# Token-to-landmark scores of a Nyström attention from 32-row array tiles on one Trainium2 core

## The chip, the cores and the metric

The kernel runs on one core of a Trainium2 chip. The metric is the device time of one execution in microseconds (us); the number for a kernel is the median of its runs. All matrix products are in float32. TensorE makes each of them in two passes, so one product in the program shows as two weight loads (engine PEld) and two matmuls (PE) in the trace. VectorE is DVE there, ScalarE is ACT, GpSimd is POOL, and the queue of SyncE is SP.

## The reference, cut to what matters

The program is a block of four stages, each added to its input after a layer norm: a causal linear attention, a mixture of experts, a Nyström attention, and the same mixture of experts again. There are 4 batches of 1024 tokens and a model width of 256. The change is in the Nyström attention, with 16 heads of width 16 and 64 landmarks:

```python
q_l = q.reshape(b, h, m, l, dh).mean(axis=3)
k_l = k.reshape(b, h, m, l, dh).mean(axis=3)
sim1 = jnp.einsum('bhid,bhjd->bhij', q, k_l)
sim2 = jnp.einsum('bhid,bhjd->bhij', q_l, k_l)
sim3 = jnp.einsum('bhid,bhjd->bhij', q_l, k)
attn1 = jax.nn.softmax(sim1, axis=-1)
attn2 = jax.nn.softmax(sim2, axis=-1)
attn3 = jax.nn.softmax(sim3, axis=-1)
attn2_inv = _moore_penrose_pinv(attn2, PINV_ITERS)
out = attn1 @ (attn2_inv @ (attn3 @ v))
```

The change is in `sim1`, the scores of every token against the 64 landmarks of its batch in each head: 1024 x 64 scores for 16 heads, each a sum over only 16 products.

## The kernel before, in words

`build_program` (L1751) runs four functions one after the other: `linear_attention`, `experts`, `nystrom_attention` (L1080) and `experts` again. Each writes one instruction list per engine, with semaphores between the engines that are all written out by hand; an engine takes its list strictly in order. The order of the stages is given by `batches` (L1185), which each engine runs with its own `project`, `pairs`, `inverse` and `rows`.

In the Nyström attention a batch passes through three parts. `pairs` makes the landmark scores and `attn3 @ v`, a pair of heads at a time. `inverse` makes the six iterations of the pseudo-inverse, with 64-row products; the projections of the next batch are woven into it. `rows` goes over the batch's eight tiles of 128 tokens (steps 0 to 7); the three steps that drain this pipeline are woven into the next batch's `pairs` (`tail`, L1189).

In step t of `rows` the engines do this, in this order:

- TensorE: the scores of tile t (L1526), the transposes of the attention output of tile t-2 (L1533), eight transposes of the exponentials of tile t-1 (L1541), the output projection of tile t-2 (L1547), transposes for the router of tile t-3 (L1554), the eight products `o` of tile t-1 with the landmark values (L1562), the router logits of tile t-3 (L1571).
- VectorE: for each half of the scores the row max (L1702) and the subtraction (L1706); then the copy of half of the transposed exponentials (L1712), the residual and the statistics of tile t-2 (L1716 to L1592), the softmax division of tile t-1 (L1725, L1728), the normalised tile t-2 (L1735) and the logits (L1739).
- ScalarE: the exponential of the first half (L1373), the copy of the transposed output (L1380), the exponential of the second half, the copy of the other half of the transposed exponentials (L1386), the copy for the router (L1391).

The scores of a tile are two products. Each takes 128 rows of `qT` (8 heads x 16) as the stationary operand and 512 columns of `k_blk`, in which a head's rows are kept in that head's 64 columns and are zero elsewhere (built by POOL at L1274). So 7/8 of each product are multiplications by zero. Product `half` goes to PSUM bank `half` and increments `s1_psum`; VectorE starts on bank 0 when the first of them has landed (L1701).

The product for `half` waits (L1525) until VectorE has subtracted the scores that stood in that bank, those of the step before. In step 0 the scores wait for the last results of `inverse`.

The first attention of the program has products of another shape at L363: 32 rows of `phi` against 256 columns, row tiles 2(g%2) and 2(g%2)+1 at a time into the banks `b_s[0]` and `b_s[1]`. Before the second such group (g odd) TensorE waits for the first group's semaphores `s_half` (L359).

Of the kernel before, what the change touches and what calls it, by code (L numbers as in the profile page):

```python
# [15 lines left out]
P = 128  # L16
# [43 lines left out]
def at_least(eng, sem, count):  # L60

    if isinstance(count, int) and count <= 0:
        return
    eng.wait_ge(sem, count)
# [1015 lines left out]
def nystrom_attention(nc, core, wqkT, wvT, woT, bqk, bv, bo, rwT, rb):  # L1080
# [11 lines left out]
    KD, BT = 2, 8  # L1092
    NB = NT // BT
    PR = 8
    ITERS = 6
    SIM1, SIM2, SIM3 = 1.0 / 64, 1.0 / 1024, 1.0 / 64
    with ExitStack() as stack:
# [53 lines left out]
                 "q_moved q_blk_ready k_blk_ready s2_psum s2_chain s2_shifted e2_ready k_ready kT_psum kT_ready "  # L1151
                 "s3_psum s3_chain neg3_ready e3_ready e3T_psum e3Ta_ready e3Tb_ready b3_psum b3_chain w_ready "
                 "xa_psum xb_psum xa_read xb_read ya_psum yb_psum ya_read yb_read "
                 "s1_psum s1_chain s1_shifted e1_ready e1T_psum e1Ta_ready e1Tb_ready o_psum o_chain o_ready oT_psum oT_ready "
                 "y_psum x_chain r_rstd xr_ready xr_kept xrT_psum xrT_ready logits_psum logits_read").split()
        S = {name: B.sem("n_" + name) for name in names if name != "xr_kept"}
        S["xr_kept"] = core.xn_kept[1]
# [78 lines left out]
        with nc.Block() as block:  # L1236
# [18 lines left out]
            @block.gpsimd  # L1255
            def _(pool):

                pool.memset(z_blk[:, :, :], 0.0).then_inc(S["made"], 1)
                pool.wait_ge(S["made"], 1)
                pool.memset(z_blk[TOP, :, 16:17], 1.0).then_inc(S["made"], 1)  # L1260
                pool.memset(z_blk[LOW, :, 33:34], 1.0).then_inc(S["made"], 1)

                def project(b, t, stage):
                    if stage == "stats":
                        pool.wait_ge(S["ln_chain"], 3 * (BT * b + t) + 3)
                        pool.tensor_tensor(rstd[:, :], mv[:, 1:2], core.minus_half[:, :], ALU.pow).then_inc(S["rstd_ready"], 1)

                def pairs(b, step):
                    if step == 2:
                        pool.wait_ge(S["sums_ready"], 2 * BT * b + 2 * BT)  # L1270

                        at_least(pool, S["s1_psum"], 2 * BT * b)
                        for k in range(KD):
                            ins = pool.tensor_tensor(k_blk[:, k, :, :], k_sum[:, k:k + 1, :].to_broadcast([P, 8, 64]),  # L1274
                                                     cst[:, C_HEAD8:C_HEAD8 + 8].unsqueeze(2).to_broadcast([P, 8, 64]), ALU.mult)
                        ins.then_inc(S["k_blk_ready"], 1)
                        pool.tensor_copy(qT[:, :, :], q_next[:, :, :]).then_inc(S["q_moved"], 1)

                def inverse(b, n, what, group):

                    tile, odd = divmod(3 * (n + 1) + what - 3, 2)
                    if group == 1 and not odd and 0 <= tile < BT and b > 0:
                        send(BT * (b - 1) + tile)

                def rows(b, step):
                    if 0 <= step - 2 < BT:
                        i = BT * b + step - 2
                        pool.wait_ge(S["x_chain"], 5 * i + 5)
                        pool.tensor_tensor(rstd2[:, :], mv2[:, 1:2], core.minus_half[:, :], ALU.pow).then_inc(S["r_rstd"], 1)
                        pool.wait_ge(S["xr_ready"], i + 1)  # L1290
                        if step == 2 and b >= 2:

                            routing.wait_scattered(pool, b - 2)
                        pool.tensor_copy(xn_all[:, i % (2 * BT), 0:256], xr[:, step % 2, :]).then_inc(S["xr_kept"], 1)

                def send(i):
                    pool.wait_ge(S["xr_kept"], i + 1)
                    routing.scatter(pool, i)

                batches(pool, project, pairs, inverse, rows)  # L1300
                for i in range(NT - BT, NT):
                    send(i)
                for g in (NB - 2, NB - 1):
                    routing.wait_scattered(pool, g)
# [92 lines left out]
            def _(pe):  # L1397
# [117 lines left out]
                def rows(b, step):  # L1515
                    if step < BT:
                        i = BT * b + step
                        if step == 0:
                            pe.wait_ge(S["q_moved"], b + 1)
                            pe.wait_ge(S["k_blk_ready"], b + 1)  # L1520
                            for ab in "ab":
                                pe.wait_ge(S["y%s_read" % ab], Y_PER * (b + 1))
                        for half in range(2):

                            at_least(pe, S["s1_shifted"], 2 * BT * b + max(2 * step + half - 1, 0))  # L1525
                            pe.matmul(bank[half][:, :], qT[:, half, P * step:P * step + P], k_blk[:, half, :, :],  # L1526
                                      start=True, stop=True).then_inc(S["s1_psum"], 1)
                    if 0 <= step - 2 < BT:
                        i, u = BT * b + step - 2, step % 2
                        pe.wait_ge(S["o_ready"], i + 1)  # L1530
                        at_least(pe, S["x_chain"], 5 * BT * b + max(5 * (step - 3) + 1, 0))
                        for k in range(KD):
                            ins = pe.transpose(bank[5][:, P * k:P * k + P], o[:, u, P * k:P * k + P], ident)  # L1533
                        ins.then_inc(S["oT_psum"], 1)
                    if 0 <= step - 1 < BT:
                        i, u = BT * b + step - 1, (step - 1) % 2
                        pe.wait_ge(S["e1_ready"], 2 * i + 2)
                        for c in range(2):
                            at_least(pe, S["e1T%s_ready" % "ab"[c]], i)
                            for pr in range(4 * c, 4 * c + 4):  # L1540
                                ins = pe.transpose(bank[2 + c][:, P * (pr % 4):P * (pr % 4) + P], e1[:, u, 2 * pr:2 * pr + 2, :], ident)  # L1541
                            ins.then_inc(S["e1T_psum"], 1)
                    if 0 <= step - 2 < BT:
                        i = BT * b + step - 2
                        pe.wait_ge(S["oT_ready"], i + 1)
                        for k in range(KD):
                            ins = pe.matmul(bank[5][:, 256:512], oT[:, k, :], wo[:, k, :], start=(k == 0), stop=(k == KD - 1))  # L1547
                        ins.then_inc(S["y_psum"], 1)
                    if 0 <= step - 3 < BT:
                        i, u = BT * b + step - 3, (step - 3) % 2  # L1550
                        pe.wait_ge(S["xr_ready"], i + 1)
                        at_least(pe, S["logits_read"], i)
                        for k in range(KD):
                            ins = pe.transpose(bank[6][:, P * k:P * k + P], xr[:, u, P * k:P * k + P], ident)  # L1554
                        ins.then_inc(S["xrT_psum"], 1)
                    if 0 <= step - 1 < BT:
                        i, u = BT * b + step - 1, (step - 1) % 2
                        at_least(pe, S["o_ready"], i)
                        for pr in range(PR):
                            if pr % 4 == 0:  # L1560
                                pe.wait_ge(S["e1T%s_ready" % "ab"[pr // 4]], i + 1)
                            ins = pe.matmul(bank[4][:, 34 * pr:34 * pr + 34], e1T[:, pr, :], z_blk[:, pr, :], start=True, stop=True)  # L1562
                        ins.then_inc(S["o_psum"], 1)

                    if 0 <= step - 3 < BT - 1 or (step - 3 == BT - 1 and isinstance(b, int) and b == NB - 1):
                        row_logits(BT * b + step - 3)
# [11 lines left out]
            def _(dve):  # L1578
# [117 lines left out]
                def rows(b, step):  # L1696
                    if step < BT:
                        for half in range(2):
                            n = 2 * (BT * b + step) + half
                            s_ps = bank[half][:, :].rearrange("p (h j) -> p h j", h=8)  # L1700
                            dve.wait_ge(S["s1_psum"], n + 1)  # L1701
                            dve.tensor_reduce(max1[:, half, :], s_ps, AX_X, ALU.max).then_inc(S["s1_chain"], 1)  # L1702
                            dve.wait_ge(S["s1_chain"], n + 1)

                            at_least(dve, S["e1_ready"], 2 * BT * b + max(2 * step + half - 1, 0))
                            dve.tensor_tensor(s1[:, half, :, :], s_ps, max1[:, half, :].unsqueeze(2).to_broadcast([P, 8, 64]),  # L1706
                                              ALU.subtract).then_inc(S["s1_shifted"], 1)
# [116 lines left out]
```

## Time and profile before

| | us |
|---|---|
| median of 3 runs | 2407.66 |
| lowest and highest run | 2403.08, 2422.68 |
| the profiled execution, its own time | 2412.61 |
| span of the profiled execution (first to last instruction) | 2410.8 |
| TensorE matmul busy | 2069.9 |
| VectorE busy | 1337.5 |
| ScalarE busy | 807.8 |
| POOL busy | 917.7 |

The profile is one execution. Times in its rows are counted from the start of the span. A row of the timeline gives the start, the time until the last of the merged instructions ends, the engine, the line, what is written and read, the shape and the number of instructions; in brackets stands how long the engine was idle before and what ended that. The windows give, for a stretch, its length, then the busy time and number of instructions of PE, PEld, DVE, ACT and POOL, the granted TensorE clock as a share of full speed, the busy share of the DMA engines and GB/s.

### The profile page before, as it was taken

How to read it: one execution, taken by the hardware profiler on the slowest of the kernel's cores; microseconds unless marked ns; L12 is line 12 of the kernel's file. 1: busy time of each engine (PE TensorE's matmuls, PEld its weight loads, DVE VectorE, ACT ScalarE, POOL GpSimd, SP SyncE). 2: the span in 40 equal slices, each digit the busy share in tenths (PEclk: the TensorE clock that was granted, in tenths of full speed). 3: DMA queues.
4: the chain of work that ended last, by engine and by line, in shares of the span. 5: the costliest groups of instructions: out<-in, count | busy, mean ns of one | idle time of the engine just before them, and what ended most of it. 6: DMA issues, size and time to landing. Idle time of an engine off the chain costs nothing. (4 is left out here: it accounts for less than half of the span.)

```text
span 2410.8 us, 42820 instructions
## 1 busy us (share of the span) xinstructions
PE 2069.9 (86%) x16520; PEld 1848.1 (77%) x16520; DVE 1337.5 (55%) x2972; ACT 807.8 (34%) x1456; POOL 917.7 (38%) x663
## 2 busy tenths in 40 slices
PE   6999999749889989884998998988864899988987
PEld 5887878549889889874776876866754899888987
DVE  3676767425555555543467666566562554654553
ACT  1222222134344334432232333323223434443442
POOL 1222333345555556551001111211214555664654
PEclk8999999669999999997899999999986999998998
DMA  9300001134344344323000000000103434432432
GB/s 371 149 10 24 32 30 35 44 108 117 82 116 100 88 107 104 98 28 127 1 2 18 17 22 18 29 19 10 38 23 105 118 94 104 116 100 79 116 89 22
DMA packets 108520, 175.43 MB, mean 73 GB/s; under 512 B 13776, under 2 KB 89040, under 8 KB 106320
## 3 DMA queue, kind: packets, MB, share of 16 engines
q1 hardware_dynamic: 79184, 135.32, 16.2%
q0 software_dynamic: 29184, 38.03, 8.6%
q8 instruction: 102, 1.67, 0.3%
q14 instruction: 50, 0.41, 0.1%
HBM read 104.31 MB, written 69.01 MB: 72 GB/s over the span
## 5 line engine op out<-in xcount | busy, mean ns | idle before, releaser
L1060 DVE TENSOR_TENSOR f_e_hT_low<-f_e_h,f_e_hT_high 128x640 fp32r<-128x640 f32 x128 | 202.6, 1595 | 96.5 <-ACT f_e_hT_high L1013 94.6
L1060 DVE TENSOR_TENSOR g_e_hT_low<-g_e_h,g_e_hT_high 128x640 fp32r<-128x640 f32 x128 | 202.6, 1595 | 96.1 <-ACT g_e_hT_high L1013 94.2
L977 PE MATMUL psum<-f_e_w_high,f_e_hT_high 128*128 128x256 f32 x640 | 195.5, 305 | 55.4 <-DVE f_e_hT_low L1060 51.9
L977 PE MATMUL psum<-g_e_w_high,g_e_hT_high 128*128 128x256 f32 x640 | 195.9, 306 | 54.1 <-DVE g_e_hT_low L1060 50.6
L978 PE MATMUL psum<-g_e_w_low,g_e_hT_high 128*128 128x256 f32 x640 | 190.6, 298 | 0.0
L979 PE MATMUL psum<-g_e_w_high,g_e_hT_low 128*128 128x256 f32 x640 | 190.4, 298 | 0.0
L978 PE MATMUL psum<-f_e_w_low,f_e_hT_high 128*128 128x256 f32 x640 | 190.1, 297 | 0.0
L979 PE MATMUL psum<-f_e_w_high,f_e_hT_low 128*128 128x256 f32 x640 | 189.6, 296 | 0.0
L977 PEld LDWEIGHTS psum<-f_e_w_high,f_e_hT_high 128*128 128x128 f32 x640 | 131.8, 206 | 64.3 <-DVE f_e_hT_low L1060 57.5
L977 PEld LDWEIGHTS psum<-g_e_w_high,g_e_hT_high 128*128 128x128 f32 x640 | 132.0, 206 | 63.3 <-DVE g_e_hT_low L1060 56.4
L962 PE MATMUL psum<-f_e_tokT_high,f_e_w_high 128*128 128x320 f32 x512 | 162.9, 318 | 1.5 <-DVE f_e_tokT_low L1036 1.5
L962 PE MATMUL psum<-g_e_tokT_high,g_e_w_high 128*128 128x320 f32 x512 | 162.9, 318 | 1.5 <-issue 1.5
L964 PE MATMUL psum<-g_e_tokT_high,g_e_w_low 128*128 128x320 f32 x512 | 158.9, 310 | 0.0
L964 PE MATMUL psum<-f_e_tokT_high,f_e_w_low 128*128 128x320 f32 x512 | 158.9, 310 | 0.0
L963 PE MATMUL psum<-f_e_tokT_low,f_e_w_high 128*128 128x320 f32 x512 | 158.8, 310 | 0.0
L963 PE MATMUL psum<-g_e_tokT_low,g_e_w_high 128*128 128x320 f32 x512 | 158.8, 310 | 0.0
L903 POOL TENSOR_TENSOR f_e_w_low<-expert_w,f_e_w_high 128x2048 fp32r<-128x2048 f32 x16 | 73.6, 4598 | 197.7 <-ACT f_e_w_high L1003 197.7
L903 POOL TENSOR_TENSOR g_e_w_low<-expert_w,g_e_w_high 128x2048 fp32r<-128x2048 f32 x16 | 73.5, 4595 | 197.6 <-ACT g_e_w_high L1003 197.6
L915 POOL DMA_INDIRECT out<-g_e_y,g_e_row_at x80 | 131.1, 1638 | 30.3 <-issue 20.1
L915 POOL DMA_INDIRECT x_middle<-f_e_y,f_e_row_at x80 | 131.0, 1638 | 30.2 <-issue 20.0
L380 PEld LDWEIGHTS psum<-a_vaug,a_sc 128*128 128x128 f32 x1024 | 129.1, 197 | 15.8 <-issue 10.9
L978 PEld LDWEIGHTS psum<-g_e_w_low,g_e_hT_high 128*128 128x128 f32 x640 | 132.7, 207 | 0.0
(275 smaller groups left out, 5434.6 us busy)
## 6 DMA issues: line engine op xcount, KB each, us to landing
expert_w<-in_w SPq DMA_DIRECT2D x64, 1024.0 KB, 5.4
slots_dram<-a_zero SPq DMA_DIRECT2D x2, 10400.0 KB, 47.0
f_e_tok<-slots_dram SPq DMA_DIRECT2D x16, 650.0 KB, 6.7
g_e_tok<-slots_dram SPq DMA_DIRECT2D x16, 650.0 KB, 6.5
x_tokens<-in_x SPq DMA_DIRECT2D x4, 1024.0 KB, 10.5
x_middle<-x_tokens SPq DMA_DIRECT2D x8, 512.0 KB, 2.9
x_tokens<-x_middle SPq DMA_DIRECT2D x4, 1024.0 KB, 9.3
out<-x_tokens SPq DMA_DIRECT2D x8, 512.0 KB, 2.9
```

The lines of the kernel that those rows point to most:

```text
L380: ins = pe.matmul(b_o[:, 17 * h:17 * h + 17], sc[:, 4 * g + j, :], vaug[:, q, h, :], start=False, stop=(h == NH - 1), skip_group_check=True)
L903: pool.tensor_tensor(w2_low[:, :, :], w2b[:, :, :], w2_high[:, :, :].bitcast(F32), ALU.subtract).then_inc(w2_split, 1)
L915: pool.indirect_dma_start(out=target[:, :], out_offset=bass.IndirectOffsetOnAxis(ap=row_at[:, v, t:t + 1], axis=0), in_=y[:, v, t, :], in_ ...
L962: pe.matmul(out, high, tokT_high[:, v, k, s], start=(k == 0), stop=False)
L963: pe.matmul(out, high, tokT_low[:, v, k, s], start=False, stop=False)
L964: ins = pe.matmul(out, low, tokT_high[:, v, k, s], start=False, stop=(k == KD - 1))
L977: pe.matmul(out, high, w2_high[:, c, :], start=(c == 0), stop=False)
L978: pe.matmul(out, high, w2_low[:, c, :], start=False, stop=False)
L979: ins = pe.matmul(out, low, w2_high[:, c, :], start=False, stop=(c == KF - 1))
L1060: dve.tensor_tensor(hT_low[:, c, :], h[:, c % RING, :], hT_high[:, c, :].bitcast(F32), ALU.subtract).then_inc(h_split, 1)
```

## The change

The scores of a tile become eight products. Each takes 32 rows (two heads of 16), a quarter of the array's rows, against the 128 columns of these two heads. The row tile r = 2j + n and the half give the place: bank n, columns 256 j + 128 half. First come the four products of the row tiles 0 and 1 (j = 0), then TensorE waits until they have landed in both banks (`s1a_half`, `s1b_half`), then the four of the row tiles 2 and 3, the last of each bank incrementing `s1a_psum` or `s1b_psum`. Both waits for VectorE's subtractions of the step before now stand ahead of the first product. VectorE's work and POOL's block-masked keys are what they were; the heads stand in another order in the banks, so the `o` products take their landmark values in another order.

```diff
-                        for half in range(2):
-
-                            at_least(pe, S["s1_shifted"], 2 * BT * b + max(2 * step + half - 1, 0))
-                            pe.matmul(bank[half][:, :], qT[:, half, P * step:P * step + P], k_blk[:, half, :, :],
-                                      start=True, stop=True).then_inc(S["s1_psum"], 1)
+                        for n in range(2):
+                            at_least(pe, S["s1_shifted"], 2 * BT * b + max(2 * step + n - 1, 0))
+                        for j in range(2):
+                            if j == 1:
+                                for ab in "ab":
+                                    pe.wait_ge(S[f"s1{ab}_half"], i + 1)
+                            for half in range(2):
+                                for n in range(2):
+                                    r, at = 2 * j + n, 256 * j + 128 * half
+                                    rows32 = slice(32 * r, 32 * r + 32)
+                                    ins = pe.matmul(bank[n][:, at:at + 128], qT[rows32, half, P * step:P * step + P],
+                                                    k_blk[rows32, half, 2 * r:2 * r + 2, :], start=True, stop=True)
+                                    if half == 1:
+                                        ins.then_inc(S["s1%s_%s" % ("ab"[n], ("half", "psum")[j])], 1)
...
-                        for pr in range(PR):
-                            if pr % 4 == 0:
-                                pe.wait_ge(S["e1T%s_ready" % "ab"[pr // 4]], i + 1)
-                            ins = pe.matmul(bank[4][:, 34 * pr:34 * pr + 34], e1T[:, pr, :], z_blk[:, pr, :], start=True, stop=True)
+                        for place in range(PR):
+                            n, j, half = place // 4, place // 2 % 2, place % 2
+                            pr = 4 * half + 2 * j + n
+                            if place % 4 == 0:
+                                pe.wait_ge(S["e1T%s_ready" % "ab"[place // 4]], i + 1)
+                            ins = pe.matmul(bank[4][:, 34 * pr:34 * pr + 34], e1T[:, place, :], z_blk[:, pr, :], start=True, stop=True)
...
-                            dve.wait_ge(S["s1_psum"], n + 1)
+                            dve.wait_ge(S["s1%s_psum" % "ab"[half]], BT * b + step + 1)
...
-                        at_least(pool, S["s1_psum"], 2 * BT * b)
+                        for ab in "ab":
+                            at_least(pool, S[f"s1{ab}_psum"], BT * b)
```

## Rows read from the trace of the kernel before

**Rows 1.** the page: busy time of each engine

```profile
PE 2069.9 (86%) x16520; PEld 1848.1 (77%) x16520; DVE 1337.5 (55%) x2972; ACT 807.8 (34%) x1456; POOL 917.7 (38%) x663
```

**Rows 2.** windows: one step of the token loop; us, busy (instructions), clock

```profile
1272.21:1279.61 7.40, 6.63 (x42) 5.03 (x42) 5.95 (x17) 2.30 (x5) 0.94 (x2) 1.00 0.00 0
```

**Rows 3.** timeline of that step: start us, us, engine, line [idle before <-releaser]

```profile
1272.21 0.30 PEld L1526 LDWEIGHTS psum<-n_k_blk,n_qT 128*128 128x128 f32 x2
...
1273.38 0.69 DVE L1702 TENSOR_REDUCE n_max<-psum 128x8 f32<-128x512 f32 x1 [0.27 <-PE psum L1526]
...
1274.03 0.38 PE L1533 MATMUL psum<-const,n_o 128*128 128x128 f32 x2
...
1275.43 0.69 DVE L1706 TENSOR_TENSOR n_s<-psum,n_max 128x512 f32<-128x512 f32 x1
...
1275.78 1.13 PE L1547 MATMUL psum<-n_wo,n_oT 128*128 128x256 f32 x4 [0.49 <-ACT n_oT L1380]
...
1276.15 0.63 ACT L1373 ACTIVATE n_e<-n_s 128x512 f32<-128x512 f32 x1 [0.42 <-DVE n_s L1706]
...
1276.69 0.58 ACT L1386 ACTIVATE n_e1T<-psum 128x512 f32<-128x512 f32 x1
...
1277.41 1.94 PE L1562 MATMUL psum<-n_z_blk,n_e1T 128*128 128x34 f32 x16 [0.28 <-ACT n_e1T L1386]
...
1279.61 0.30 PEld L1526 LDWEIGHTS psum<-n_k_blk,n_qT 128*128 128x128 f32 x2
```

**Rows 4.** timeline of the first three steps of batch 0

```profile
1247.20 0.30 PEld L1526 LDWEIGHTS psum<-n_k_blk,n_qT 128*128 128x128 f32 x2 [0.72 <-issue]
...
1248.36 0.69 DVE L1702 TENSOR_REDUCE n_max<-psum 128x8 f32<-128x512 f32 x1 [1.83 <-PE psum L1526]
1249.09 0.69 DVE L1706 TENSOR_TENSOR n_s<-psum,n_max 128x512 f32<-128x512 f32 x1
...
1249.84 0.30 PEld L1526 LDWEIGHTS psum<-n_k_blk,n_qT 128*128 128x128 f32 x2 [1.48 <-DVE n_s L1706]
...
1252.12 1.04 PE L1541 MATMUL psum<-const,n_e 128*128 128x128 f32 x8
...
1253.06 0.69 DVE L1706 TENSOR_TENSOR n_s<-psum,n_max 128x512 f32<-128x512 f32 x1
...
1255.09 1.97 PE L1562 MATMUL psum<-n_z_blk,n_e1T 128*128 128x34 f32 x16 [1.93 <-ACT n_e1T L1386]
```

**Rows 5.** timeline of the first attention, its first 32-row products, PE then PEld

```profile
27.18 0.70 PE L363 MATMUL psum<-a_qm,a_phi 32*128 32x256 f32 x4 [2.12 <-POOL a_qm L277]
...
28.88 3.47 PE L413 MATMUL psum<-a_xlnT,a_wqk 128*128 128x128 f32 x16
...
28.04 0.33 PEld L363 LDWEIGHTS psum<-a_qm,a_phi 32*128 32x128 f32 x4 [0.56 <-PE psum L363]
```

**Rows 6.** timeline of the first attention: 32-row products between full ones, PEld

```profile
310.48 0.97 PEld L380 LDWEIGHTS psum<-a_vaug,a_sc 128*128 128x128 f32 x8 [0.33 <-issue]
311.48 0.30 PEld L363 LDWEIGHTS psum<-a_qm,a_phi 32*128 32x128 f32 x4
312.11 0.19 PEld L443 LDWEIGHTS psum<-a_wo,a_oT 128*128 128x128 f32 x1 [0.33 <-issue]
```

**Rows 7.** timeline of the first attention: sixteen passes, PE

```profile
305.20 2.05 PE L413 MATMUL psum<-a_xlnT,a_wqk 128*128 128x128 f32 x16
```

**Rows 8.** windows around grants below full; us, busy (instructions), clock

```profile
1614.93:1622.98 8.05, 8.05 (x42) 5.84 (x42) 6.15 (x17) 2.51 (x5) 0.94 (x2) 0.79 0.07 23
...
1256.87:1264.80 7.93, 7.39 (x36) 4.93 (x36) 5.67 (x14) 2.13 (x4) 0.42 (x1) 0.78 0.00 0
28.47:31.88 3.41, 3.41 (x18) 3.00 (x15) 1.61 (x3) 0.00 (x0) 0.00 (x0) 0.50 1.03 430
38.70:48.94 10.24, 10.24 (x44) 8.28 (x43) 4.14 (x13) 1.32 (x4) 0.55 (x1) 0.50 1.01 423
1247.20:1301.80 54.60, 47.84 (x257) 33.69 (x258) 41.19 (x102) 16.86 (x34) 4.72 (x10) 0.94 0.03 10
```

More of the change, by code:

```diff
@@ L1153, in nystrom_attention @@
                  "xa_psum xb_psum xa_read xb_read ya_psum yb_psum ya_read yb_read "
-                 "s1_psum s1_chain s1_shifted e1_ready e1T_psum e1Ta_ready e1Tb_ready o_psum o_chain o_ready oT_psum oT_ready "
+                 "s1a_psum s1b_psum s1a_half s1b_half s1_chain s1_shifted e1_ready e1T_psum e1Ta_ready e1Tb_ready o_psum o_chain o_ready oT_psum oT_ready "
                  "y_psum x_chain r_rstd xr_ready xr_kept xrT_psum xrT_ready logits_psum logits_read").split()
```

## The prediction

> **What bounds the kernel now.** I read the page first, then one step of the token loop by its windows, then that step's timeline, then the first steps of a batch, and last the places where 32-row products already run. The page [rows 1] shows TensorE busy for 86% of 2410.8 us; the profiled execution took 2412.61 us, 4.95 above the median of the runs (2407.66). This share does not answer whether a cheaper score product shortens anything, so the question goes to the stretch that holds it: `rows`, eight steps in each of four batches, 32 in all.
>
> A steady step lasts 7.40 us, with TensorE busy 6.63 and VectorE 5.95 of it [rows 2]. Neither is full. What closes the loop is a chain through three engines [rows 3]. The scores' first weight load is at 1272.21. VectorE starts its first max at 1273.38, 1.17 later: it waits for bank 0 alone, the first of two products. Four VectorE operations (max, subtract, max, subtract) run back to back to 1276.12, 2.74 in all; the second product is long done when they come to it. Then ScalarE's second exponential (1276.15) and, queued behind it, the copy L1386 (1276.69 to 1277.27), which releases TensorE's `o` products at 1277.41. These and four short passes for the logits follow without a gap, and the next scores load at 1279.61. So 1.17 + 2.74 + 1.29 + 2.20 = 7.40. TensorE has slack in it: it waits 0.50 for L1380 ahead of L1547 and 0.28 ahead of `o`. VectorE has nothing else ready while it waits for a score.
>
> The reader is to see that the loop contains not the time TensorE spends on scores, but the time from their first load to the moment when **VectorE may read bank 0**.
>
> **The change part by part.** *One product group.* Removed per step: two products of 128 rows by 512 columns, each two passes (four in 1.72: 1.83 from the first load to the transposes at 1274.03 [rows 3], less a first load of 0.11). Added: eight products of 32 rows by 128 columns, again two passes each, in two groups of four. In a group the row tiles 0 and 1 (then 2 and 3) go to banks 0 and 1, so two run at a time, and each row tile streams 2 x 2 x 128 columns. The first attention has the same load: there a row tile streams 2 x 256 columns, two tiles at a time, and the four passes last 0.70 from first load to last result [rows 5]. I take 0.70 for a group.
>
> *The wait between the groups.* The second group waits for the first group's results, on TensorE itself. In the first tile of the first attention nothing stands between two such groups: the first ends at 27.88, the next load is at 28.04 [rows 5]. That is 0.16. All of the step's later TensorE work (transposes, L1547, `o`) is queued behind this wait.
>
> *Going over to 32-row tiles.* Eight full loads from 310.48 end at 311.45, the last began 0.19 earlier, and at their spacing of 0.11 the next was due at 311.37; the 32-row load came at 311.48 [rows 6]. So 0.11 more.
>
> *Hand-over.* Each bank now gets its last quarter in the second group, so VectorE can start only when everything is done: 0.11 + 0.70 + 0.16 + 0.70 + 0.03 (from one engine's end to the next one's start, as 1276.12 to 1276.15) = 1.70, against 1.17. That is **+0.53 a step**. Both ends: were the passes to run one by one at 0.11, a group would take four spacings more, 1.14, and the hand-over 0.11 + 1.14 + 0.16 + 1.14 + 0.03 = 2.58 (+1.41); were all four row tiles to run at once without a wait it would be 0.11 + 0.70 + 0.03 = 0.84 (-0.33). I take +0.53, since rows 5 show both the pairing and the wait.
>
> *What TensorE saves.* Before, the transposes behind the scores start 1.83 after the first score load. After: 0.11 + 0.70 + 0.16 + 0.63, the last being a group and the way back to full tiles (311.48 to 312.11) [rows 6]; 1.60 in all. The 0.23 saved lies ahead of L1547's wait for ScalarE, which itself comes 0.53 later, so I cost it at nothing.
>
> *Steps 2 to 7* of a batch: 6 x 4 x 0.53 = 12.7 us.
>
> *Steps 0 and 1.* Before, the product into bank 0 for step 1 is loaded at 1249.84, right after VectorE's first subtract of step 0 (ends 1249.78), and VectorE goes through both steps without a gap: from 1247.20 to 1253.75, 6.55 [rows 4]. After, scores wait for both subtracts of the step before, and VectorE has nothing to do meanwhile. Step 0: 0.70 + 0.16 + 0.70 + 0.03 = 1.59 (a change of tiling was there already, from the 64-row products ahead), and 2.74 on VectorE: 4.33. Then 0.06 to the load, 1.59 and 2.74: 8.72. That is 2.17 a batch, 8.7 us. In steps 2 to 7 this stricter wait is free: the subtracts ended more than 3 us earlier.
>
> *Costed at nothing:* the other order of the `o` products (the same sixteen passes, the first eight still on the first copy), the two semaphores that POOL waits for instead of one (scores that ended long before), the renamed waits of VectorE.
>
> *The clock.* In a batch's 54.6 us the granted clock averages 0.94 [rows 8], two stretches of 3.41 us at 0.5, that is 1.2 instead of 2.4 GHz. One comes where TensorE had waited 1.93 us for L1386 ahead of the first `o` [rows 4]; step 2 then takes 7.93 instead of 6.96 (7.40 less the 0.44 of logits that it has not yet), so 0.97. The other falls in a later step, as one of 8.05, so 0.65 [rows 8]. After the change TensorE stands idle from 1.56 to 4.39 on the count above, 2.8 us between step 0's scores and step 1's. The scores of step 1 and the transposes behind them (1.04 [rows 4]) are over at 4.39 + 1.6 + 1.0 = 7.0, and the first `o` comes 1.34 after the last subtract, as before, at 10.06: 3.0 idle instead of 1.93. At the start of the kernel the clock fell right after a few such 32-row products with idle time around them: sixteen passes took 3.47 instead of 2.05 in a stretch granted 0.50 [rows 5, 7, 8]. I expect a lower clock already at step 1's scores and at the first `o`: 0.85 for the scores (just over half of 1.59 again) and 1.4 for `o` (3.47 - 2.05 for sixteen passes), 2.25 a batch beyond today's; and one more later step at 0.65. That is 2.9 a batch, 11.6 us; bounds 0 and twice that, 23.
>
> *Sum:* 12.7 + 8.7 + 11.6 = 33.0 us on 2412.6, so 2445.6 for a profiled execution; against the median, 2407.7 + 33 = **2441 us**, 1.4% slower. By the bounds of the clock: 2429 to 2452.
>
> **The rivals.** *The clock costs nothing new.* Then 21.4 us remain: 2429. For it: in a steady step TensorE's 6.63 us of work shrink by 0.23 only. Against: the long waits of steps 0 and 1, which are where it falls today.
>
> *The clock stays at half through the steps.* TensorE's part of the loop (1.70 and 2.20) stretches by 3.47/2.05, 1.7: 2.9 + 2.74 + 1.29 + 3.7 = 10.6, or +3.2 a step; 24 x 3.2 + 8.7 + 9 = 95, so 2503. For it: bursts and waits alternate. And in the first tiles of the kernel, with their 32-row products, the grant stayed at 0.50 for 10.24 us on end [rows 8]. Against: in `rows` of today each low stretch was a single one. The Trainium skill (TensorE: Matmul & The Clock Gate, HAM oscillation) describes just such a kernel, where each short burst of products meets a cold clock again.
>
> *Not slower: all row tiles at once.* If TensorE overlapped the second group with the first, the hand-over would be 0.84, and steps 2 to 7 would gain 24 x 0.33 = 7.9; steps 0 and 1 would still lose (0.73 + 2.74 + 0.06 + 0.73 + 2.74 - 6.55 = 0.45) x 4 = 1.8. That gives 2402, level with before. It decides where the hand-over comes below 1.17. Against: the second group's wait, which stands in the code, and the 0.16 of rows 5. The Trainium skill (same page, Part 3: Packing small matmuls) measured 3.07 times for four 32-row tiles; by it alone the 1.72 of four passes would become 0.56, an estimate from that page. No row here shows four at once.
>
> *The pairs do not overlap:* the change does not do what it says. Then +1.41 x 24 = 33.8, and for steps 0 and 1 twice 2.47 instead of 1.59 on 8.72, so 3.93 x 4 = 15.7: 2457 with today's clock. Against: rows 5, where four passes of 256 columns take 0.70.
>
> **How the numbers follow.** Forecast 0.58, clock unchanged 0.22, clock at half 0.09, all tiles at once 0.06, no overlap 0.05. The range 2412 to 2464 leaves out most of the half-clock case, the case of 2402 and the tails. A measurement of this kernel can tell about 1% (24 us) from no change, so the limit lies at 2432. Below it lie most of the unchanged clock (0.13), some of the forecast (0.12) and 2402 (0.05): 0.30 within 1%. Faster by over 1% needs 24 us, more than any case gives: 0.02. Slower: 0.68.
>
> **What would show it.** Right: VectorE's first max 1.7 us after a step's first score load, and starting with both banks done; two row tiles starting together and a gap of 0.16 between the groups; steps of 7.93 at full clock; 8.7 from step 0's first load to step 1's last subtract; more low grants in each batch's first 15 us. Wrong: a hand-over at 1.2 or below, steps of 7.40, or a TensorE that is still busy when the copy L1386 ends.

## The result and the profile after

The changed kernel takes 2509.97 us (median), against 2415.17 for the kernel before in the same comparison: ratio 1.040, 95% interval 1.031 to 1.048. It is slower by 4.0%. Ratios, here and below, leave out executions that ran in a slower state (one of four of each kernel here), and a profiled or single execution below may be in either state. Forecast were 2441 and a range up to 2464, so the sign was right and the size far too small.

Two lines of the page after; TensorE is busy for longer, though the change was to take work from it:

```profile
span 2499.6 us, 43651 instructions
...
PE 2145.0 (86%) x16904; PEld 1939.9 (78%) x16904; DVE 1337.8 (54%) x2972; ACT 809.1 (32%) x1456; POOL 918.2 (37%) x663
```

First a step of the token loop at full clock, in the timeline of the kernel after (start us, us, engine, line, [idle before <-releaser]; L1534 are the scores, L1714 and L1718 VectorE's max and subtract, L1574 the `o` products):

```profile
1461.94 0.52 PEld L1534 LDWEIGHTS psum<-n_k_blk,n_qT 32*128 32x128 f32 x8
1461.95 0.71 PE L1534 MATMUL psum<-n_k_blk,n_qT 32*128 32x128 f32 x8
...
1462.81 0.55 PEld L1534 LDWEIGHTS psum<-n_k_blk,n_qT 32*128 32x128 f32 x8 [0.35 <-PE psum L1534]
1462.85 0.71 PE L1534 MATMUL psum<-n_k_blk,n_qT 32*128 32x128 f32 x8 [0.18 <-PE psum L1534]
...
1463.56 0.69 DVE L1714 TENSOR_REDUCE n_max<-psum 128x8 f32<-128x512 f32 x1 [0.47 <-PE psum L1534]
...
1465.61 0.69 DVE L1718 TENSOR_TENSOR n_s<-psum,n_max 128x512 f32<-128x512 f32 x1
...
1465.96 1.13 PE L1557 MATMUL psum<-n_wo,n_oT 128*128 128x256 f32 x4 [1.16 <-ACT n_oT L1381]
...
1466.33 0.63 ACT L1374 ACTIVATE n_e<-n_s 128x512 f32<-128x512 f32 x1 [0.42 <-DVE n_s L1718]
...
1466.87 0.58 ACT L1387 ACTIVATE n_e1T<-psum 128x512 f32<-128x512 f32 x1
...
1467.59 1.95 PE L1574 MATMUL psum<-n_z_blk,n_e1T 128*128 128x34 f32 x16 [0.28 <-ACT n_e1T L1387]
...
1469.89 0.52 PEld L1534 LDWEIGHTS psum<-n_k_blk,n_qT 32*128 32x128 f32 x8
```

This answers to [rows 3]. From the first score load (1461.94) the second group is loaded 0.87 later, and VectorE's first max comes at 1463.56, 1.62 after the load instead of 1.17. From there the chain is the old one: 2.74 to the end of the last subtract (1466.30), then ScalarE, then `o` at 1467.59 after the same wait of 0.28. From `o` to the next score load it is 2.30 instead of 2.20, as the change to 32-row tiles now stands ahead of that load. TensorE's wait ahead of L1557 has grown from 0.49 to 1.16: there lies the time that it saved. The period is 7.95 instead of 7.40.

Now this step and two of batch 0, each from first max to first max, in windows (length, busy time and instructions of PE, PEld, DVE, ACT, POOL, then the granted clock):

```profile
1463.56:1471.51 7.95, 6.33 (x53) 5.42 (x54) 5.95 (x17) 2.31 (x5) 0.95 (x2) 1.00 0.00 0
1276.10:1287.65 11.55, 11.29 (x54) 9.89 (x54) 5.95 (x16) 2.40 (x5) 0.95 (x2) 0.50 0.01 1
1287.65:1296.44 8.79, 8.52 (x53) 7.30 (x54) 5.95 (x16) 2.40 (x5) 0.95 (x2) 0.69 0.00 0
```

The same work lasts 7.95 at a granted clock of 1.00, 11.55 at 0.50 and 8.79 at 0.69. TensorE is busy 6.33 us of the first and 11.29 of the second. That is where the time went. The four token loops, each from the first max of step 0 to the last subtract of step 7, with their sum, after:

```profile
1252.31:1319.53 67.22, 60.34 (x322) 51.88 (x323) 38.94 (x95) 15.64 (x31) 4.73 (x10) 0.59 0.03 9
1440.22:1501.49 61.27, 50.10 (x322) 42.86 (x323) 38.94 (x95) 15.35 (x31) 4.75 (x10) 0.75 0.03 9
1625.45:1695.01 69.56, 62.67 (x323) 54.18 (x323) 38.94 (x95) 15.64 (x31) 4.75 (x10) 0.56 0.03 8
1792.01:1861.60 69.59, 62.73 (x321) 54.21 (x322) 38.95 (x95) 15.64 (x31) 4.75 (x10) 0.55 0.03 8
sum 267.64, PE 235.84 PEld 203.13 DVE 155.77 ACT 62.29 POOL 18.98; mean PE 58.96 PEld 50.78 DVE 38.94 ACT 15.57 POOL 4.75
```

and before (batches 0 and 3 and the sum of all four):

```profile
1248.36:1299.29 50.93, 44.52 (x240) 31.16 (x239) 39.01 (x95) 15.47 (x31) 4.72 (x10) 0.93 0.03 11
...
1726.60:1777.38 50.78, 44.38 (x240) 31.47 (x239) 39.08 (x95) 15.46 (x31) 4.74 (x10) 0.93 0.03 11
sum 203.73, PE 178.02 PEld 125.20 DVE 156.22 ACT 61.83 POOL 18.94; mean PE 44.50 PEld 31.30 DVE 39.06 ACT 15.46 POOL 4.73
```

The four loops grow from 203.7 to 267.6 us, by 63.9, and the granted clock in them falls from 0.93 to between 0.55 and 0.75. The spans of the two profiled executions differ by 88.8. Of the other 24.9, 3.9 lie ahead of the first max, where both kernels do the same, 16.4 between the loops and 4.6 behind the last. The first varies by far more from run to run for one kernel, as the repeats below show; so the experiments are judged by the loops. The 16.4 between the loops do not vary so; the repeats come back to them.

The first steps of batch 0 after, which answer to [rows 4]:

```profile
1250.70 0.55 PEld L1534 LDWEIGHTS psum<-n_k_blk,n_qT 32*128 32x128 f32 x8 [0.73 <-issue]
...
1252.31 0.69 DVE L1714 TENSOR_REDUCE n_max<-psum 128x8 f32<-128x512 f32 x1 [2.29 <-PE psum L1534]
...
1254.36 0.69 DVE L1718 TENSOR_TENSOR n_s<-psum,n_max 128x512 f32<-128x512 f32 x1
...
1255.16 0.96 PEld L1534 LDWEIGHTS psum<-n_k_blk,n_qT 32*128 32x128 f32 x8 [3.04 <-DVE n_s L1718]
...
1257.80 0.69 DVE L1714 TENSOR_REDUCE n_max<-psum 128x8 f32<-128x512 f32 x1 [2.75 <-PE psum L1534]
...
1261.88 3.63 PE L1574 MATMUL psum<-n_z_blk,n_e1T 128*128 128x34 f32 x16 [2.18 <-ACT n_e1T L1387]
...
1280.80 3.47 PE L1574 MATMUL psum<-n_z_blk,n_e1T 128*128 128x34 f32 x16
```

Step 1's scores (1255.16) wait for step 0's last subtract (1254.36 + 0.69). They hand over after 2.64 (1257.80) instead of 1.61 in step 0, and the first `o` takes 3.63 instead of 1.97: the clock is already at half (0.50 from 1257.80 to 1264.00). The last row shows another `o`, of a later step, at 3.47: the low clock does not stay behind in the opening.

### The profile page after: what moved, and what is told of

It reads as the page before. It is cut to its first block and busy times, and to the rows that moved or that the text cites. A ratio compares the mean times of both kernels' runs of the same rounds, so it can differ in the third digit from the quotient of the medians.

```text
span 2499.6 us, 43651 instructions
## 1 busy us (share of the span) xinstructions
PE 2145.0 (86%) x16904; PEld 1939.9 (78%) x16904; DVE 1337.8 (54%) x2972; ACT 809.1 (32%) x1456; POOL 918.2 (37%) x663
## 5 line engine op out<-in xcount | busy, mean ns | idle before, releaser
L1290 POOL TENSOR_TENSOR n_rstd<-n_mv,minus_half 128x1 f32<-128x1 f32 x32 | 17.6, 551 | 317.0 <-DVE n_mv L1604 317.0
```

## The experiments

Theory 1: the loop lengthens by the later hand-over (about 21 us), and the rest is TensorE's clock, low because the 32-row scores leave most of the array's rows out. Theory 2: the clock falls because TensorE waits longer. Theory 3: 32-row products are slower in themselves. In all kernels a filling product is one whose result nobody reads, into bank 7, which is free in the loop. Loops are shown as above: a batch's length, busy times, granted clock; then the sum of four.

**Filling TensorE's waits.** The changed kernel with

```diff
+                def fill(n):
+                    for _ in range(n):
+                        pe.matmul(bank[7][:, :], ident, k_blk[:, 0, :, :], start=True, stop=True)
...
+                        if step == 0:
+                            fill(3)
...
+                        if step < BT:
+                            fill(3 if step == 1 else 1)
```

the first behind the scores, the second behind the transposes of the exponentials.

> The changed kernel with full-array products put into TensorE's waits, whose results nobody reads: three after the scores of step 0, three behind the transposes of step 1, one behind those of every later step (each 0.86 us at full clock). Theory 1 (the loss beyond 21 us is TensorE's clock, low because the 32-row scores leave most of the array out): the granted clock in the token loop returns to 0.9 or more, steps to 7.95, the kernel to about 2425 (2415 to 2440). Theory 2 (the clock falls because TensorE waits longer in every step): the same, since the waits are filled. Theory 3 (not the clock; 32-row products or the change of tiling are slower in themselves): no gain or a loss, 2500 or more.

```profile
1251.44:1306.48 55.04, 51.43 (x344) 39.75 (x345) 39.03 (x95) 15.33 (x31) 4.72 (x10) 0.92 0.03 11
...
1754.10:1811.21 57.11, 53.19 (x346) 39.45 (x347) 39.05 (x95) 15.33 (x31) 4.74 (x10) 0.90 0.03 10
sum 224.33, PE 209.18 PEld 158.34 DVE 156.14 ACT 61.33 POOL 18.93; mean PE 52.29 PEld 39.58 DVE 39.04 ACT 15.33 POOL 4.73
```

Ratio to before 1.009 (1.002 to 1.016). With more work for TensorE the kernel is 3% faster than the changed one. The loops come to 224.3, 20.6 over before, where the hand-over and the stricter wait were worked out as 21.4; the clock is at 0.90 to 0.92, nearly that of before, and most later steps take 7.95. Theory 3 falls. The filling takes back 43.3 us of the loops' growth, and the clock comes back with it; but theories 1 and 2 still say the same.

**The waits alone, and the 32 rows alone.** The kernel before in two versions. In the first VectorE waits for both full products:

```diff
-                            dve.wait_ge(S["s1_psum"], n + 1)
+                            dve.wait_ge(S["s1_psum"], 2 * (BT * b + step) + 2)
...
+                        for half in range(2):
+                            at_least(pe, S["s1_shifted"], 2 * BT * b + max(2 * step + half - 1, 0))
                         for half in range(2):
-                            at_least(pe, S["s1_shifted"], 2 * BT * b + max(2 * step + half - 1, 0))
```

> The kernel before, with its two full products, but VectorE starts only when both are there, and TensorE starts them only after both subtractions of the step before. Hand-over 2.02 instead of 1.17: 24 x 0.85 = 20.4, steps 0 and 1 by 3.0 a batch = 12: 32 us by the waits alone, so about 2440. Theory 1: the clock in the loop stays near 0.9, the kernel at 2435 to 2455. Theory 2: the clock falls as in the changed kernel (0.55 to 0.76), the kernel comes to 2490 or more. Theory 3: 2440.

```profile
1273.32:1336.02 62.70, 46.85 (x238) 34.46 (x239) 38.98 (x95) 15.26 (x31) 4.72 (x10) 0.89 0.03 9
...
1799.79:1867.81 68.02, 52.81 (x238) 36.87 (x239) 39.00 (x95) 15.26 (x31) 4.74 (x10) 0.79 0.03 8
sum 257.07, PE 197.95 PEld 141.94 DVE 155.96 ACT 61.01 POOL 18.93; mean PE 49.49 PEld 35.48 DVE 38.99 ACT 15.25 POOL 4.73
...
1305.18:1313.44 8.26, 6.63 (x42) 5.03 (x41) 5.96 (x16) 2.30 (x5) 0.94 (x2) 1.00 0.01 2
```

In the second the waits stay, and the operands are cut to 32 rows, so the products over the other 96 rows are left out:

```diff
-                            pe.matmul(bank[half][:, :], qT[:, half, P * step:P * step + P], k_blk[:, half, :, :],
+                            pe.matmul(bank[half][:, :], qT[0:32, half, P * step:P * step + P], k_blk[0:32, half, :, :],
```

> The kernel before with its two products of 512 columns cut to rows 0 to 31 of the stationary and moving operands; it leaves out the products over the other 96 rows, so only two of each half's eight heads get scores. Waits, columns and the time of the products stay as before but for the change of tiling (0.1 a step). Theory 1: the clock in the loop falls much as in the changed kernel, below 0.85, the kernel to 2440 or more. Theory 2: the clock stays at 0.93, 2410 to 2415. Theory 3: the steps are longer at full clock.

```profile
1242.54:1303.37 60.83, 59.29 (x235) 41.80 (x234) 40.03 (x94) 16.08 (x31) 4.72 (x10) 0.66 0.03 9
...
1771.97:1827.90 55.93, 53.05 (x235) 36.97 (x234) 39.60 (x94) 15.67 (x31) 4.74 (x10) 0.76 0.03 10
sum 241.71, PE 234.32 PEld 165.15 DVE 159.63 ACT 63.80 POOL 18.94; mean PE 58.58 PEld 41.29 DVE 39.91 ACT 15.95 POOL 4.73
...
1801.86:1809.36 7.50, 6.88 (x41) 5.00 (x40) 5.96 (x17) 2.30 (x5) 0.95 (x3) 1.00 0.00 1
```

Ratios 1.034 (1.020 to 1.047) and 1.023 (1.012 to 1.034). In the profiled execution of the first, 25 us of its loss lie ahead of the first max (1273.32 instead of 1248.36), where nothing was changed; the loops decide. Neither theory had all of it. With the waits alone, steps at full clock take 8.26 (last row of its fence), as worked out, and the loops should have come to 203.7 + 32 = 236; they came to 257.1, with the clock at 0.79 to 0.89. So longer waits also lower the clock, which theory 1 had not expected. With 32 rows alone a step at full clock takes 7.50, hardly longer than before, and TensorE is busy 234 of 241.7 us; yet the clock is at 0.64 to 0.76 and the loops are 38 us longer. The changed kernel has both, the longest loops and, but for one batch at 0.75, the lowest clock of the four. The two runs at full clock also part the theories: TensorE stands idle for 1.63 us of a step with the waits alone (8.26 less 6.63) and for 1.62 in the changed kernel (7.95 less 6.33), yet the first had 0.79 to 0.89 and the second 0.55 to 0.75.

**Filling with 32 rows.** The filled kernel, with

```diff
-                        pe.matmul(bank[7][:, :], ident, k_blk[:, 0, :, :], start=True, stop=True)
+                        pe.matmul(bank[7][:, :], ident[0:32, :], k_blk[0:32, 0, :, :], start=True, stop=True)
```

> The filled kernel with each filling product cut to 32 rows: as many instructions and columns in the same waits, a quarter of the array's rows. If TensorE's clock follows how long it is at work, the loops come to 224 to 232, as with full products. If it follows how much of the array the products take, the filling does little: 245 to 285 (each product also brings two changes of tiling), granted clock in the loops below 0.8.

```profile
1270.81:1358.23 87.42, 85.76 (x342) 64.33 (x342) 38.98 (x95) 15.62 (x31) 4.72 (x10) 0.51 0.02 7
...
sum 349.91, PE 344.39 PEld 258.61 DVE 155.94 ACT 62.50 POOL 18.92; mean PE 86.10 PEld 64.65 DVE 38.99 ACT 15.62 POOL 4.73
...
1315.29:1328.69 13.40, 13.21 (x55) 10.39 (x56) 5.95 (x17) 2.40 (x5) 0.94 (x2) 0.50 0.00 0
```

One execution: 2618.9 us. TensorE is busy in 344 of 350 us, more than in any other kernel here, and the clock is at 0.50 to 0.51 through all four loops; a step takes 13.40 (last row). The same waits filled with 128 rows gave 0.90 to 0.92. Theory 2 in its plain form, that waiting TensorE is all that lowers the clock, falls. The added changes of tiling are in these 13.4 as well; the clock is read beside them. Changes of tiling in the scores alone are not the cause, as the filled kernel has them at 0.90 to 0.92. What it is about 32-row products stays open: the cut to 32 rows here, and in the kernel with 32 rows alone, also leaves three quarters of the columns of `k_blk` zero, and here it adds changes of tiling, and no run parts these from the number of rows.

**Where in the loop.** The filled kernel with the filling in steps 2 to 7 alone, `fill(0)`, `fill(0 if step == 1 else 1)`, and in steps 0 and 1 alone, `fill(3)`, `fill(3 if step == 1 else 0)`. They ran once each, 2469.0 and 2506.4 us:

> The changed kernel with filling products in steps 2 to 7 alone. The excess of the changed kernel's four token loops over the filled ones is 267.6 - 224.3 = 43. If the opening steps have their own share: they keep the half clock (steps 0 and 1 take 5.5 and 10.3), the later ones 7.95 to 8.6, and the loops come to 235 to 250. If only the steady steps matter: 225 to 230.

```profile
1264.10:1322.70 58.60, 50.54 (x332) 41.67 (x333) 38.99 (x95) 15.34 (x31) 4.72 (x10) 0.81 0.03 10
...
sum 236.06, PE 203.81 PEld 167.20 DVE 155.88 ACT 61.46 POOL 18.93; mean PE 50.95 PEld 41.80 DVE 38.97 ACT 15.37 POOL 4.73
```

> The changed kernel with filling products in steps 0 and 1 alone: step 0 takes 4.5, step 1 7.6 to 8; the later ones fall to half clock again and again, 8.8 to 11.6, and the loops come to 240 to 260. If a good opening keeps the clock up by itself: 225 to 232.

```profile
1268.20:1331.74 63.54, 61.16 (x334) 49.96 (x335) 38.94 (x95) 15.63 (x31) 4.72 (x10) 0.68 0.03 9
...
sum 257.18, PE 243.11 PEld 196.85 DVE 155.82 ACT 62.32 POOL 18.93; mean PE 60.78 PEld 49.21 DVE 38.96 ACT 15.58 POOL 4.73
```

Against the filled kernel's 224.3, leaving the opening unfilled costs 11.7 us (2.9 a batch) and leaving the later steps unfilled 32.9 (8.2 a batch); together 44.6, against 43.3 for the changed kernel. With the later steps unfilled, three of the four batches go over to steps of 11.55 at 0.50 and 8.8 at 0.69 by turns, as in the changed kernel.

**No wait between groups.** The changed kernel with 64-row tiles, upper rows to bank 0 and lower rows to bank 1:

```diff
+                        for half in range(2):
+                            for n in range(2):
+                                rows64 = slice(64 * n, 64 * n + 64)
+                                ins = pe.matmul(bank[n][:, 256 * half:256 * half + 256], qT[rows64, half, P * step:P * step + P],
+                                                k_blk[rows64, half, 4 * n:4 * n + 4, :], start=True, stop=True)
+                                if half == 1:
+                                    ins.then_inc(S["s1%s_psum" % "ab"[n]], 1)
...
-                            pr = 4 * half + 2 * j + n
+                            pr = 4 * half + 2 * n + k
```

with the loop over `j` and its waits gone.

> The changed kernel with 64-row tiles: four products of 64 rows by 256 columns, upper rows to bank 0 and lower rows to bank 1, so that two run at once and no group has to wait for another. Hand-over 0.11 + 0.11 + 0.85 + 0.16 + 0.03 = 1.26, steps 7.50 at full clock, step 1 later by 1.4 a batch through the stricter wait: 8 us by the waits, 2415. Theory 1: the scores use half of the array's rows at a time twice over, the clock falls now and then: 2415 to 2460, between the two kernels. Theory 2: the waits are nearly those of before: 2415 to 2420. Theory 3: between the two.

```profile
1295.15:1352.57 57.42, 46.01 (x266) 37.81 (x267) 38.98 (x95) 15.34 (x31) 4.72 (x10) 0.79 0.03 10
...
1811.41:1869.12 57.71, 46.99 (x266) 38.52 (x267) 38.99 (x95) 15.24 (x31) 4.74 (x10) 0.76 0.03 10
sum 230.94, PE 187.12 PEld 153.41 DVE 155.93 ACT 61.04 POOL 18.95; mean PE 46.78 PEld 38.35 DVE 38.98 ACT 15.26 POOL 4.74
```

> The 64-row tiles with the same filling products as in the first filled kernel. It joins both terms. If hand-over and granted clock are all there is: steps of 7.50 at full clock, step 1 later by 1.3, so the four token loops (first max to last subtract of a batch, summed) take 203.7 + 2.4 + 5.2 = 211 (207 to 216) with a granted clock of 0.9 or more; the ratio to before about 1.003. If row tiles cost something else, 220 or more.

```profile
1270.80:1322.29 51.49, 47.90 (x290) 34.84 (x291) 38.96 (x95) 15.36 (x31) 4.73 (x10) 0.97 0.03 11
...
sum 207.28, PE 192.77 PEld 140.05 DVE 155.82 ACT 61.41 POOL 19.00; mean PE 48.19 PEld 35.01 DVE 38.96 ACT 15.35 POOL 4.75
...
1289.04:1296.54 7.50, 6.89 (x47) 5.30 (x48) 5.95 (x17) 2.31 (x5) 1.34 (x3) 1.00 0.01 2
```

Ratios 1.012 (0.997 to 1.026) without and 1.005 (0.999 to 1.012) with the filling. A step at full clock takes 7.50 in both, as worked out. Unfilled, the clock is at 0.76 to 0.79 and the loops at 230.9, between the two kernels. Filled, they come to 207.3, at the low end of the 207 to 216 expected: the sum of 211 went by the clock of before, and the first batch here had 0.97. The Trainium skill (TensorEngine Tiling (Array Packing), Restrictions and Gotchas) says that row tiles running at once belong in different PSUM banks. This kernel keeps to that without a wait, since a row tile never leaves its bank.

**The kernel before, filled:** two products behind the transposes of step 1, one of 256 columns in the later steps.

> The kernel before with filling products: two behind the transposes of step 1, one of 256 columns behind those of each later step, into the waits that stand there (1.93 and 0.5 us). If today's two low stretches a batch (0.97 and 0.65 us) come from these waits, the four token loops fall from 203.7 to about 198 (196 to 202) and the granted clock in them rises from 0.93 to 0.97 or more; the kernel at 0.997 of before, less than can be measured. If the clock does not follow TensorE's waits here: 203 to 206.

```profile
1295.02:1343.98 48.96, 45.95 (x256) 32.12 (x255) 38.77 (x95) 15.26 (x31) 4.72 (x10) 1.00 0.03 12
...
sum 199.02, PE 187.28 PEld 130.83 DVE 155.55 ACT 61.45 POOL 18.93; mean PE 46.82 PEld 32.71 DVE 38.89 ACT 15.36 POOL 4.73
```

The loops fall to 199.0, with the clock at 0.93 to 1.00, so the two low stretches a batch [rows 8] hang on those waits, in the batches at 1.00 altogether. The kernel's ratio is 1.003 (0.998 to 1.008): no difference that can be measured, and no version here beats the kernel before.

**Repeats.** The two kernels once more, one execution each (2474.2 and 2533.3 us), sums of the four loops, before and then after:

> The kernel before once more, unchanged: four token loops of 203.7 us at first, 202 to 207 expected; the time from the start to the first max, 1248.4 at first, and the rest between and behind the loops may differ by tens of us.

```profile
sum 205.12, PE 179.68 PEld 126.07 DVE 156.34 ACT 61.60 POOL 18.94; mean PE 44.92 PEld 31.52 DVE 39.09 ACT 15.40 POOL 4.74
```

> The changed kernel once more, unchanged, for how far its four token loops repeat: 267.6 us at first, 255 to 280 expected (which steps fall to half clock depends on where they lie).

```profile
sum 264.71, PE 230.25 PEld 198.49 DVE 155.96 ACT 62.02 POOL 18.93; mean PE 57.56 PEld 49.62 DVE 38.99 ACT 15.51 POOL 4.73
```

The loops repeat: 205.1 beside 203.7, and 264.7 beside 267.6. The time ahead of them does not: in the second execution of the kernel before the first max came at 1302.8 us instead of 1248.4, with nothing changed. Between the loops the changed kernel is longer both times: 341.7 and 344.9 us against 325.3 and 330.2, so about 15 of the 16.4 us came again. The low clock may carry over there: in the first executions the 10.5 us behind the second loop were granted 0.68 after (1501.49 to 1512.00) and 1.00 before (1466.87 to 1477.40). No run tests it, and the kernel before, filled, also took 337.3 there.

## Why the prediction was wrong

- *What bounds the loop* held. The chain of four terms is the same after; its first, the time to VectorE's first max, has grown by 0.45 and its last by 0.10.
- *Hand-over.* Forecast +0.53 a step; the period at full clock went from 7.40 to 7.95, +0.55. The 0.11 for the change of tiling belongs ahead of the first load, where 0.10 was measured, and not into the hand-over, which took 1.62 and not 1.70; the sum is the same. The group takes 0.71 (0.70 forecast; 1.14 would be passes one by one), and the second group's load comes 0.15 behind the first group's end (0.16 forecast). The rivals "no overlap" and "all tiles at once" fall with that.
- *Steps 0 and 1, and the sum at full clock.* 21.4 forecast; the filled kernel, with a clock little below that of before, shows 20.6.
- *What TensorE saves* was rightly costed at nothing for the chain. For the clock the longer idle time of a step (1.62 us instead of 0.77) was costed at nothing too; the kernel with the waits alone, idle for 1.63, lost 21 us beyond its chain.
- *The clock in the opening.* 2.25 a batch forecast, 2.9 measured with the filling taken from the opening alone. Step 1's hand-over lost 1.03 (0.85 forecast), the first `o` 1.66 (1.4).
- *The clock in the later steps* is the term that failed: "one more later step at 0.65", 2.6 us in all. Measured are 32.9 for the four batches. I took the price of a low stretch from the kernel before, where a step falls once and the next is at full clock. After the change a step that falls is followed by others, in three of the four batches by turns 11.55 at 0.50 and 8.8 at 0.69. The rival "clock at half through the steps", with 0.09, gave +3.2 for each step and 2503; the measured steps lie on both sides of its 10.6. That its time is close is luck: it puts 95 us into the loops, which grew by 64. Its chance was too small, because I weighed TensorE's busy time (6.63 us less 0.23) and not that the products are on 32 rows, although rows 8 show 10.24 us at 0.50, with TensorE busy throughout, in the tiles with 32-row products.
- *The Trainium skill* (TensorE: Matmul & The Clock Gate, HAM oscillation) tells of bursts that meet a cold clock again and again, because of the waits between them. The low clock did come back again and again, but not behind such waits alone: in a step at 0.50 TensorE was busy for 11.29 of 11.55 us, and in the run filled with 32 rows it hardly waited and the clock stayed at half.

Left open: the 24.9 us of the profiled difference outside the loops, of which some 15, between the loops, came again in the repeats; what it is about 32-row products that lowers the clock; and how far the 32 rows and the longer waits share the 43.3 us, since each alone lowers the clock and their effects do not simply add (38 us, of which 2.4 the change of tiling, and 21 alone).

## What to carry to other kernels

Ask of a cheaper product first when the engine that waits for it gets its first piece, not how long TensorE is at it: two products one after the other, read one by one, handed over earlier than eight small ones that end together. Then ask what becomes of TensorE's clock when products that take all 128 rows are replaced by products on 32: compare the granted clock of the stretch in windows before and after, and put products on all 128 rows into the waits for a test, which parts the clock from the chain in one run. A low stretch priced from a kernel where it comes alone is no price for one where it returns.

## What the runs showed of the hardware

TensorE busy for 98% of four loops (344 of 350 us) was granted a mean clock of 0.50 to 0.51 when its filling and its scores were 32-row products; with filling of 128 rows, 93% busy, it was 0.90 to 0.92. With scores of 32 rows in otherwise unchanged steps it was 0.64 to 0.76, against 0.93 with 128 rows. With 1.62 and 1.63 us idle in a step at full clock, it was 0.55 to 0.75 with scores on 32 rows and 0.79 to 0.89 on 128. I had expected the clock to follow TensorE's busy time.
